# Four graph layers on one core: norms in halves, another bank for the gated units, another order of the attention queues

**Profile.** The page is one execution under the profiler, slowest core; times in us unless marked ns, Lnnn a source line. Parts: engine busy times, 40 slices in busy tenths (PEclk is TensorE's granted clock), DMA queues, the critical chain, the costliest instruction groups (busy, mean ns, idle before and its releaser), DMA issues. The chain is left out here.

```text
span 3518.2 us, 59431 instructions
## 1 busy us (share of the span) xinstructions
PE 2778.3 (79%) x22076; PEld 1933.2 (55%) x22076; DVE 2543.6 (72%) x6099; ACT 1540.6 (44%) x1692; POOL 99.0 (3%) x166
## 2 busy tenths in 40 slices
PE   5767999948977899999997458888786578778773
PEld 2335999944433344444453246676675466666673
DVE  6566999962245666777764578988886688989885
ACT  3326999930001000000002266666662667777761
POOL 0000000000000000000000000000000001001000
PEclk9987999978988999999998788998988789999986
DMA  9951433325638522222210022111210212112110
GB/s 381 426 224 32 120 110 102 106 59 185 214 107 321 223 72 75 73 72 75 68 36 0 22 77 79 60 67 71 79 59 1 78 59 79 59 59 79 59 40 20
DMA packets 79509, 363.12 MB, mean 103 GB/s; under 512 B 13688, under 2 KB 19104, under 8 KB 65696
## 3 DMA queue, kind: packets, MB, share of 16 engines
q1 hardware_dynamic: 78016, 358.18, 29.0%
q10 hardware_dynamic: 1248, 1.98, 0.2%
HBM read 358.41 MB, written 1.70 MB: 102 GB/s over the span
## 5 line engine op out<-in xcount | busy, mean ns | idle before, releaser
L1698 ACT ACTIVATE ta_junk<-ta_p,ta_neg_thr 128x3327 bf16<-128x3327 f32 x182 | 559.1, 3072 | 98.4 <-DVE ta_neg_thr L1799 84.2
L1269 PE MATMUL psum<-sa_wa,h 128*128 128x512 f32 (+1 forms) x1092 | 521.3, 564 | 0.0
L1206 DVE SCALAR_TENSOR_TENSOR sa_wa<-sa_adj,psum 128x512 f32<-128x512 f32 (+1 forms) x546 | 343.7, 646 | 163.2 <-PE psum L1249 152.5
L693 ACT ACTIVATE l_sign<-l_lb,l_r 128x896 bf16<-128x896 f32 (+1 forms) x416 | 374.2, 978 | 5.4 <-DVE l_g L638 2.9
L1594 PE MATMUL psum<-l_keys,ta_q 64*128 64x416 f32 x832 | 228.8, 673 | 133.9 <-DVE ta_p L1762 133.9
L1677 ACT COPY ta_pT<-psum 128x512 f32<-128x512 f32 (+1 forms) x364 | 189.3, 556 | 269.5 <-PE psum L1605 267.4
L1269 PEld LDWEIGHTS psum<-sa_wa,h 128*128 128x128 f32 x1092 | 203.2, 192 | 173.3 <-issue 149.3
L1605 PE MATMUL psum<-ident,ta_p 128*128 128x128 f32 x1352 | 207.8, 289 | 105.4 <-ACT ta_pT L1677 66.4
L734 PE MATMUL psum<-l_v,l_g 128*128 x8112 | 277.9, 194 | 10.8 <-DVE l_g L638 10.8
L1229 ACT COPY l_esT<-psum 128x512 f32<-128x512 f32 (+1 forms) x7 | 3.9, 556 | 623.7 <-PE psum L1239 623.7
L734 PEld LDWEIGHTS psum<-l_v,l_g 128*128 128x128 bf16 x8112 | 267.4, 98 | 14.9 <-issue 11.9
(11 more groups left out here) (358 smaller groups left out, 4314.2 us busy)
## 6 DMA issues: line engine op xcount, KB each, us to landing
hT<-in_adj_tiles SPq DMA_DIRECT2D x52, 1664.0 KB, 6.8
pr_rows<-in_adj SPq DMA_DIRECT2D x26, 1664.0 KB, 16.8
pr_adj<-in_adjT SPq DMA_DIRECT2D x26, 1664.0 KB, 16.7
ss_adj<-in_adjT SPq DMA_DIRECT2D x52, 832.0 KB, 4.4
cw_adj<-in_adjT SPq DMA_DIRECT2D x52, 832.0 KB, 7.1
sa_adj<-in_adjT SPq DMA_DIRECT2D x156, 256.0 KB, 2.7
l_adj<-in_adjT SPq DMA_DIRECT2D x52, 448.0 KB, 3.2
l_adj<-in_adjT SPq DMA_DIRECT2D x52, 384.0 KB, 3.1
```

The costliest lines, as they stand in the source:

```text
L693: nc.scalar.activation(sign[:, u, h, 0:n * P], lb[:, h, i0 * P:(i0 + n) * P], ACT.Sign, bias=r_of[:, ds(j * H + h, 1)]).then_inc(signs_rea ...
L1206: nc.vector.scalar_tensor_tensor(wa[:, n % 2, h, 0:w], a[:, n % ring, 0:w], 0.0, k.ps[:, Q + h, 0:w], MIN if s else MAX, MUL).then_inc(m.w ...
L1269: nc.tensor.matmul(k.ps[:, ACC + h, 0:w], k.h[:, j, :], wa[:, n % 2, h, 0:w], start=s == 0 and j == 0, stop=False, skip_group_check=True). ...
L1698: nc.scalar.activation(junk[:, :], row_of(i), func, bias=neg_thr[:, i % 2:i % 2 + 1], accum_out=column).then_inc(counted, 1)
```

**Old kernel.**

| | us |
|---|---|
| time, median of 3 runs (lowest, highest) | 3522.57 (3520.54, 3524.56) |
| the profiled execution, own time | 3520.06 |
| its span | 3518.2 |
| TensorE matmul busy | 2778.3 (79%) |
| VectorE busy | 2543.6 (72%) |
| ScalarE busy | 1540.6 (44%) |
| GpSimd busy | 99.0 (3%) |

**Computes.**

```python
h = maximum(layernorm(x), 0);  x = x + L0(h, adj)        # propagate and multiply
h = maximum(layernorm(x), 0);  x = x + L1(h, adj, ...)   # attention with four heads
h = maximum(layernorm(x), 0);  x = x + L2(h, adj, ...)   # signed attention, then two gated units:
    # _gru_cell(s, h): r = sigmoid(..), z = sigmoid(..), n = tanh(inn + r * hn); (1 - z) * n + z * h
    # return de[:, None] * edge_output + dn[:, None] * node_output
h = maximum(layernorm(x), 0);  x = x + L3(h, adj, ...)

def L3(X, S, W1, W2, W3, U1, U2, ln_g, ln_b):
    R = (S + eye) / (S + eye).sum(-1)
    Z, Xf, Xa = 0, X, X
    for n in range(2):
        A = top_p_attention(Xa, W1, W2, W3)   # softmax(q @ k.T), smallest set of mass 0.9, rescaled
        Xf = R @ Xf
        Xa = A @ Xa
        Z = Z + Xf @ U1[n].T + Xa @ U2[n].T
    h = X + Z
    return (h - h.mean(-1)) / sqrt(h.var(-1) + 1e-5) * ln_g + ln_b
```

**Change tried.** Norms work in two halves (16 and 10 tiles), and the weights of the later layers are loaded on the DMA queue in the block of one of them. In the gated units the turned tiles go to the bank of the node unit's `NEW_IN` instead of `RESET`, each product waits for what its own bank needs, and the rows are added one operation earlier. The products that end each attention step turn and multiply in one block, and in the second step the final norm and its store follow in the same block, two of its passes on GpSimd. The attention queues are written in another order for each step. The edit of `layer_norm` follows `statistics` below; the edit of ScalarE's queue moves the logarithm ahead of the second group of copies.

```diff
+HALVES = ((0, 16, BANKS[0:4]), (16, T, BANKS[4:NB]))
+def statistics(k, dve, link, source, xc, sq, centred, squared, var_ready, root_ready):
+    for first, end, _ in HALVES:
+        mean = k.s1[:, first:end]
+        link(nc.vector.reduce_sum(mean, source[:, first:end, :], X))
+        link(nc.vector.tensor_scalar(mean, mean, 1.0 / P, None, MUL))
+        nc.vector.tensor_tensor(xc[:, first:end, :], source[:, first:end, :], bcast(mean, P), SUB).then_inc(centred, 1)
+    for g, (first, end, _) in enumerate(HALVES):
+        dve.wait_ge(squared, g + 1)
+        link(nc.vector.reduce_sum(var, sq[:, first:end, :], X))
+        nc.vector.tensor_scalar(var, var, 1.0 / P, LN_EPS, MUL, ADD).then_inc(var_ready, 1)
...
-            late_weights(k, c, until_layer3)
-            layer_norm(k, "l2")
+            layer_norm(k, "l2", late_weights(k, c, until_layer3))
...
+    TURNED = 4 + NEW_IN
...
-                    pe.wait_ge(gated[kind], 2 * b)
-                    pe.wait_ge(mixed[kind], b)
-                    if kind:
-                        pe.wait_ge(added, b)
                 for part in (RESET, UPDATE):
+                    if b:
+                        pe.wait_ge(gated[kind], 2 * (b - 1) + part + 1)
...
+                if b:
+                    pe.wait_ge(mixed[kind], b)
                 nc.tensor.matmul(bank(kind, NEW_H, w), whh[:, gate], k.hT[:, at], start=True, stop=True
...
+                if b and kind:
+                    pe.wait_ge(added, b)
                 nc.tensor.matmul(bank(kind, NEW_IN, w), wih[:, gate], inT[:, at], start=True, stop=True
...
                 candidate(b, 0)
-                blend(b, 0)
                 if b:
                     add_to_rows(b - 1)
+                blend(b, 0)
```

```diff
+def turn_and_add_product(k, source, dest, w, z, norm=None):
+    ahead = 3
...
+            for b in range(NB + ahead):          # TensorE
+                if b < NB:
+                    turn(b)
+                if b >= ahead:
+                    multiply(b - ahead)
...
+            statistics(k, dve, link, z, xc, sq, centred, squared, var_ready, root_ready)
+            for g, (first, end, _) in enumerate(HALVES):
+                inverse_spread(k, dve, link, g, root_ready)
+                dve.wait_ge(gained, g + 1)
+                nc.vector.tensor_tensor(sq[:, first:end, :], sq[:, first:end, :], bcast(k.s4[:, first:end], P), MUL
+                                        ).then_inc(scaled, 1)
+                dve.wait_ge(scaled, g + 1)
+                dve.wait_ge(shifted, 1)
+                nc.vector.tensor_tensor(k.x[:, first:end, :], k.x[:, first:end, :], sq[:, first:end, :], ADD
+                                        ).then_inc(finished, 1)
...
+                nc.gpsimd.tensor_tensor(k.x[:, :, :], k.x[:, :, :], spread(shift, 0, T), ADD).then_inc(shifted, 1)
+                for g, (first, end, _) in enumerate(HALVES):
+                    pool.wait_ge(var_ready, g + 1)
+                    nc.gpsimd.tensor_tensor(sq[:, first:end, :], xc[:, first:end, :], spread(gain, first, end), MUL
+                                            ).then_inc(gained, 1)
...
+                for g, (first, end, _) in enumerate(HALVES):   # DMA queue
+                    sp.wait_ge(finished, g + 1)
+                    sp.dma_start(k.out[:, first:end, :], k.x[:, first:end, :]).then_inc(stored, 16)
...
-            to_features(k, new, k.hT, f"l3{n}")
-            add_product(k, k.hT, c["u2T"][:, at], z, n)
-        layer_norm(k, "l3_out", source=z, affine=(c["ln_g"], c["ln_b"]))
+            turn_and_add_product(k, new, k.hT, c["u2T"][:, at], z, (c["ln_g"], c["ln_b"]) if n == STEPS - 1 else None)
```

More of the change, by code:

```diff
@@ L135, in bcast, with inverse_spread, squares_and_roots, layer_norm @@
     return ap.unsqueeze(2).to_broadcast([ap.shape[0], ap.shape[1], n])
-def layer_norm(k, who, source=None, affine=None):
+HALVES = ((0, 16, BANKS[0:4]), (16, T, BANKS[4:NB]))
+def statistics(k, dve, link, source, xc, sq, centred, squared, var_ready, root_ready):
+    nc = k.nc
+    for first, end, _ in HALVES:
[4 more added lines that the diff above has]
+    for g, (first, end, _) in enumerate(HALVES):
+        var = k.s2[:, first:end]
+        dve.wait_ge(squared, g + 1)
+        link(nc.vector.reduce_sum(var, sq[:, first:end, :], X))
+        nc.vector.tensor_scalar(var, var, 1.0 / P, LN_EPS, MUL, ADD).then_inc(var_ready, 1)
+    dve.wait_ge(var_ready, 2)
+def inverse_spread(k, dve, link, g, root_ready):
+    nc = k.nc
+    first, end, _ = HALVES[g]
+    var, root, inverse = (s[:, first:end] for s in (k.s2, k.s3, k.s4))
+    dve.wait_ge(root_ready, g + 1)
+    link(nc.vector.reciprocal(inverse, root))
+    link(nc.vector.tensor_tensor(inverse, inverse, var, MUL))
+    link(nc.vector.tensor_tensor(inverse, inverse, root, ADD))
+    link(nc.vector.tensor_scalar(inverse, inverse, 0.5, None, MUL))
+    link(nc.vector.reciprocal(inverse, inverse))
+def squares_and_roots(k, act, xc, sq, centred, squared, var_ready, root_ready):
+    nc = k.nc
+    for g, (first, end, _) in enumerate(HALVES):
+        act.wait_ge(centred, g + 1)
+        nc.scalar.activation(sq[:, first:end, :], xc[:, first:end, :], ACT.Square).then_inc(squared, 1)
+    for g, (first, end, _) in enumerate(HALVES):
+        act.wait_ge(var_ready, g + 1)
+        nc.scalar.activation(k.s3[:, first:end], k.s2[:, first:end], ACT.Sqrt).then_inc(root_ready, 1)
+def layer_norm(k, who, loads=()):
     nc, ctx = k.nc, ExitStack()
-    source = k.x if source is None else source
     with ctx:
@@ L148, in layer_norm, with _ @@
         turned, taken_dve, taken_act = (k.sem(n, ctx) for n in ("ln_turned", "ln_taken_dve", "ln_taken_act"))
-        own, own_act = k.sem("ln_dve", ctx), k.sem("ln_act", ctx)
+        own = k.sem("ln_dve", ctx)
+        arrived = k.sem("ln_arrived", ctx)
         block = ctx.enter_context(nc.Block())
+        if loads:
+            @block.sync
+            def _(sp):
+                for dest, source in loads:
+                    sp.dma_start(dest[:], source).then_inc(arrived, 16)
+                sp.wait_ge(arrived, 16 * len(loads))
         @block.vector
@@ L154, in _ @@
             link = Chain(dve, own)
[L155 to L174, removed]
@@ L175, in _ @@
-            nc.vector.scalar_tensor_tensor(k.h[:, :, :], xc[:, :, :], 0.0, bcast(k.s4[:, :], P),
-                                           MAX, MUL).then_inc(h_ready, 1)
+            statistics(k, dve, link, k.x, xc, sq, centred, squared, var_ready, root_ready)
+            for g, (first, end, _) in enumerate(HALVES):
+                inverse_spread(k, dve, link, g, root_ready)
+                nc.vector.scalar_tensor_tensor(k.h[:, first:end, :], xc[:, first:end, :], 0.0,
+                                               bcast(k.s4[:, first:end], P), MAX, MUL).then_inc(h_ready, 1)
@@ L195, in _ @@
         @block.tensor
         def _(pe):
[L197 to L203, removed]
+            for g, (_, _, banks) in enumerate(HALVES):
+                pe.wait_ge(h_ready, g + 1)
+                for b, c, w in banks:
+                    for t in range(c // P, (c + w) // P):
+                        last = nc.tensor.transpose(k.psf[:, t * P:(t + 1) * P], k.h[:, t, :], k.ident[:, :])
+                    last.then_inc(turned, 1)
@@ L219, in late_weights @@
     shapes = {**passing, **kept}
[L220 to L229, removed]
+    return [(c[n], d[n].to_broadcast([P, rows[n]]) if n in rows else d[n]) for n in shapes]
 def load_and_propagate(k, c, y, dinv):
@@ L744, in halves @@
     return [(0, i0 * P, w), (w, i0 * P + w, w)]
[L747 to L771, removed]
 def where_signed(k, engine, signed=True):
@@ L1318, in turn @@
                 for t in range(w // P):
-                    last = nc.tensor.transpose(k.ps[:, 4, t * P:(t + 1) * P], both[:, b % 2, t * P:(t + 1) * P],
+                    last = nc.tensor.transpose(k.ps[:, TURNED, t * P:(t + 1) * P], both[:, b % 2, t * P:(t + 1) * P],
                                                k.ident[:, :])
@@ L1385, in add_to_rows @@
                     i = col // P + t
-                    last = nc.vector.scalar_tensor_tensor(k.x[:, i, :], k.ps[:, 4, t * P:(t + 1) * P], k.diag[:, i:i + 1],
+                    last = nc.vector.scalar_tensor_tensor(k.x[:, i, :], k.ps[:, TURNED, t * P:(t + 1) * P], k.diag[:, i:i + 1],
                                                           k.x[:, i, :], MUL, ADD)
@@ L1645, in _ @@
                 a, b = 2 * r, 2 * r + 1
[L1646 to L1664, removed]
+                if EVALS == 2:
+                    if exists(r + 1):
+                        make_logits(a + 2, (0, 1))
+                    if exists(r):
+                        walk(a)
+                    if exists(r + 1):
+                        make_logits(a + 2, (2, 3))
+                    if exists(r):
+                        end_walk(a)
+                    if exists(r + 1):
+                        make_logits(b + 2, (0, 1))
+                    if exists(r):
```

(300 more changed lines are left out.)

45 lines of the change are left out of this document (4 added, 41 removed).

**Outcome.**

| | before | after |
|---|---|---|
| time, median (lowest, highest), 4 runs each | 3521.56 us (3513.47, 3524.56) | 3437.55 us (3432.08, 3440.69) |
| the profiled execution, own time | 3520.06 us | 3439.09 us |
| its span | 3518.2 us | 3437.3 us |

A forecast was written before the change was run, and what follows sets the result against it. The prediction took no one engine to bound the whole span, each change acting on its own stage's path. Its terms, 12.5 + 12 + 30 + 17 + 8 = 79.5 us off 3522.6, gave 3443 us, range 3415 to 3480.

The forecast's parts named there:

- Weights beside a norm: Later layers' weight loads, which ran alone for 13 us, cost nothing beside the longer norm: 12.5 us less.
- Norms in halves: Three norms: halves fill VectorE's 3.04 us idle for the squares and overlap turning: 4 us less each, 12 us together.
- Gated units: Layer 2's gated units: a bank's loop falls from 18.2 us to 12.5 to 13.5 us; 30 us less over six banks.
- Attention: Both attention steps: removing VectorE's 1.02 us threshold wait saves 13 us in the first, 4 us in the second.
- the second step's 4 us: Second attention step: most of the threshold gain may return as a wait for the logarithm, leaving 4 us less.
- Last products and norm: Ends of both attention steps and final norm: 2 us per step from one block, 4 us from the norm; 8 us less.
- The rival: New attention order: copies or TensorE's second walk wait 3.5 us more in 26 pairs, 91 us back, 3534 us; slower: 0.04.

**Why the prediction was right in sum and wrong in two terms.**

The kernel went from 3521.56 to 3437.55 us, ratio 0.9762; forecast were 3443 us, 79.5 us less. The main cause is the gated units of layer 2: their stage took 126.6 us before and 81.0 us after, and with that part alone put back the kernel took 3477.85 us, 40 us more. Only the gated units and the attention queues were put back by themselves; the other terms are read from their stages in the traces before and after. Term by term:

- *Weights beside a norm, 12.5 us forecast.* Right: VectorE's idle time ahead of the norm before layer 2 fell from 18.9 to 5.8 us, 13.1 us, once the loads started together with that norm.
- *Norms in halves, 4 us forecast for each of three.* Right: the norms before layers 1, 2 and 3 fell from 26.6 to 22.3, from 27.1 to 23.1 and from 29.2 to 24.9 us, up to the next stage's first copy or product. VectorE's wait for the squares (3.04 us) is gone.
- *Gated units, 30 us forecast.* The mechanism was right, the size was not: 45.6 us by the stage. The forecast took a bank for one loop: turn the joined result, six products of one unit, candidate, tanh and blend. The step that failed is the length of this loop, put at 12.5 to 13.5 us; it is 11.1 us. The trace shows the loop itself: from the start of one turning to the candidate, with the six products between, 5.9 us, and from there to the next turning 5.2 us. The forecast had given a time for the products alone (0.86 us each), so which other part it put too long is not known. The other unit's six products run on TensorE in the meantime and just fit: TensorE is busy 73.3 of 81.1 us, waits 0.2 us in a bank, and the stage's granted clock is 0.98 of full speed. Banks also took 18.0 to 19.3 us before, and the forecast had 18.2 us for all. Two parts of the gain were shown apart. With the old gated units and five more products in each wait, whose result is overwritten, the stage took 112.0 us, not 124.0: so 12 us were the price of products that ran at the lower of the two levels of the clock (1.2, not 2.4 GHz) after 5.0 us of idle time, 2.04 us for the first product instead of 1.02. The rest is the wait itself. With only the bank and its one wait changed the stage took 85.3 us and the kernel 3434.44 us; the last 4.3 us of the stage came from its other two edits, which were not run apart; going by the trace, from the earlier adding.
- *Attention, 17 us forecast: 13 in the first step, 4 in the second.* Too much. With the old queues put back the kernel took 3444.43 us, 7 us more than with the new ones; the two intervals touch, though every one of its runs is slower than every run of the kernel after. By one traced execution of each kernel, the first step of the attention took 698.4 us before and 701.9 with the old queues put back, and 688.5 to 691.7 us in the four kernels with the new ones. So 7 to 13 us came of the 13: VectorE's wait for the first threshold, 11.2 us in eleven pairs, is gone, but waits for logits (3.9 us) and, in the kernel after, more idle time behind a branch (30.4 us instead of 25.1) took part of it back. The step that failed is the second step's 4 us: it took 744.4 and 745.4 us with the old queues and 741.0 to 747.6 us with the new ones, no gain that can be told from the spread. There the threshold's wait went as well, but ScalarE's logarithm is not ready where VectorE now asks for it, 13.5 us in ten pairs, with 9.7 us for logits. The forecast had feared this wait, and still counted 4 us past it.
- *Last products and norm, 8 us forecast.* Right in sum: the final norm and store fell from 36.9 to 31.7 us, the last turning and products from 11.1 to 9.8 us, and those of the first step from 11.1 to 10.1 us, 7.5 us together. The forecast had 2 us for each of the two turnings and 4 for the norm.

So 15.6 us too little in one term and 4 to 10 us too much in another partly cancelled: that the sum came within 6 us is in part luck. The rival, copies and logits that wait 3.5 us more in each of 26 pairs, named waits that did come; on VectorE those for logits came to under 1 us a pair.

The Trainium skill ("TensorE: Matmul & The Clock Gate", section "What's actually happening") says that the throttled clock is the default and that activity releases it. The trace agrees, with a product at 2.04 us behind an idle wait and at 1.13 us where the wait was filled with other products.

**What to carry to other kernels.**

A wait on TensorE can cost twice: once for itself and again for the slower products behind it; when a row says that the first products after a wait take double, count both. When a PSUM bank is shared, ask which product of the group writes last and put the reused bank there: here the bank with its one wait gave 38.7 of the stage's 43 us. Add up a loop part by part from rows of the trace before its length is forecast: here the parts made 11.1 us, not 13. A wait that disappears from an engine that is nine tenths busy is not yet a gain; look for what that engine will ask for next, and whether it is there. Where a stage's length differs by up to 7 us between kernels that share its code, as the second attention step's did (741.0 to 747.6 us), judge a change of that size by several executions, and by the part that it acts on.

**What the runs showed that was not expected.**

GpSimd held VectorE up in the final norm. The timeline of the kernel after:

```profile
3415.89 1.48 DVE L153 TENSOR_REDUCE s<-on_squares 128x10 f32<-128x1280 f32 x1
3416.06 7.48 POOL L2145 TENSOR_TENSOR on_squares<-on_centred,ln_g_sb 128x2048 f32<-128x2048 f32 x2 [12.65 <-DVE s L154]
...
3417.40 3.18 DVE L154 TENSOR_SCALAR s<-s 128x10 f32<-128x10 f32 x1
...
3420.61 0.25 DVE L164 RECIPROCAL s<-s 128x16 f32<-128x16 f32 x1
3420.90 2.67 DVE L165 TENSOR_TENSOR s<-s 128x16 f32<-128x16 f32 x1
3423.60 0.17 DVE L166 TENSOR_TENSOR s<-s 128x16 f32<-128x16 f32 x1
```

Two operations of VectorE on 10 and 16 columns took 3.18 and 2.67 us, where the same operations of the other half took 0.17 us (3415.80 and 3429.09), and each ended just as one of GpSimd's two passes (4.49 and 2.88 us) did; the reduction and the reciprocal beside them were not held up. That is 5.5 us on the path of the end. What the norm would take with the gain on VectorE was not tried. The forecast had looked only at VectorE stalling GpSimd.

The Trainium skill ("SBUF — State Buffer", section "SBUF: two separate sides") describes a port pair that GpSimd shares with VectorE's two-port operations and with those that read two inputs from SBUF, as an exclusive lock, which the one that starts first keeps for its whole instruction. The trace agrees: the 16-column operation with two inputs took 2.67 us, until GpSimd's pass had ended.

The idle time behind the attention's rarely taken branch has two sizes, about 1.2 and about 3.5 us, in every kernel that was run; in the kernel after 14 of 26 were long. What decides between them was not tried.
